# Two layer norms split and moved ahead of the stage barriers, GpSimd's casts put behind the first, and the mixer's context matrix taken per pair of heads

**Profiler page.** One profiled execution on the slowest core, in us unless ns is written; L12 is line 12 of the kernel. 1 busy time (PEld: TensorE's weight loads), 2 busy tenths in 40 slices (PEclk: granted clock), 3 DMA queues, 4 the chain that ended last, 5 costly groups with the idle time before them and its releaser, 6 DMA issues.

```text
span 1894.0 us, 28044 instructions
## 1 busy us (share of the span) xinstructions
PE 1675.4 (88%) x8475; PEld 918.8 (49%) x8475; DVE 1270.5 (67%) x3345; ACT 412.2 (22%) x992; POOL 928.5 (49%) x1130
## 2 busy tenths in 40 slices
PE   6999999998789995999997888989898888989867
PEld 4358777775344442444444443535344343434323
DVE  5469898895466114601235788887978888887854
ACT  2100000001210221100122333333343333333222
POOL 1037666664000451000001677777777777777774
PEclk9989999998789997999998899999999999999899
DMA  4000000002201676000003999999999999999996
GB/s 158 0 1 2 2 2 2 2 2 72 74 28 67 154 155 174 0 0 0 0 0 115 340 398 410 406 410 408 408 409 405 409 408 402 399 401 400 409 410 273
DMA packets 118876, 384.38 MB, mean 203 GB/s; under 512 B 14204, under 2 KB 19708, under 8 KB 118762
## 3 DMA queue, kind: packets, MB, share of 16 engines
q0 software_dynamic: 97536, 348.17, 48.3%
q1 hardware_dynamic: 21226, 34.70, 5.3%
HBM read 368.73 MB, written 14.09 MB: 202 GB/s over the span
## 4 chain that ended last, share of the span: by engine, by line
PE 55%; DVE 14%; DMA 11%; issue 5%; POOL 5%; ACT 2%; DVEq 1%; POOLq 0%; SPq 0%; ACTq 0%
PE PS L1857 13%; PE PS L1567 9%; DMA ARENA<-in_L_ffn_w_dram,WREG 7%; PE PS L1735 5%; PE PS L1544 4%; DVE ARENA L1351 3%; POOL ARENA L684 3%; PE PS L1674 2%; PE PS L1652 2%; PE PS L1826 2%; PE PS L1685 2%; PE PS L1619 2%; PE PS L1772 2%; PE PS L1723 2%; DMA XN<-in_L_ffn_w_dram,WREG 2%
## 5 line engine op out<-in xcount | busy, mean ns | idle before, releaser
L684 POOL DMA_INDIRECT ARENA<-in_L_ffn_w_dram,WREG x416 | 412.5, 992 | 425.8 <-DVE WREG L1325 290.4
L1857 PE MATMUL PS<-ARENA 128*128 128x512 f32 x832 | 395.5, 626 | 81.2 <-ACT ARENA L838 81.2
L838 ACT ACTIVATE ARENA<-ident,WREG 128x128 f32<-128x128 f32 x640 | 231.5, 396 | 522.5 <-DVE WREG L1360 323.2
L606 POOL TENSOR_TENSOR XNT<-WREG,wparts 128x128 bf16 x400 | 212.2, 552 | 219.6 <-issue 128.3
L1857 PEld LDWEIGHTS PS<-ARENA 128*128 128x128 f32 x832 | 162.1, 200 | 289.6 <-issue 169.0
L1567 PEld LDWEIGHTS PS<-XNT,WREG 128*128 128x128 bf16 x2800 | 165.9, 98 | 49.5 <-issue 44.3
L1567 PE MATMUL PS<-XNT,WREG 128*128 128x128 bf16 x2800 | 178.7, 220 | 2.7 <-POOL XNT L606 1.3
L1033 DVE TENSOR_SCALAR WREG<-iota,edgef,windows 128x1280 bf16<-128x1280 int16 x280 | 168.4, 661 | 10.4 <-PE PS L1567 10.4
L1351 DVE CUSTOM_DVE_ANT_0 ARENA<-wparts,ARENA 128x512 f32<-128x512 f32 x208 | 136.9, 691 | 47.1 <-DMA ARENA<-in_L_ffn_w_dram,WREG 46.9
L1351 DVE CUSTOM_DVE_ANT_0 ARENA<-edgef,ARENA 128x512 f32<-128x512 f32 x208 | 135.1, 690 | 33.9 <-DMA ARENA<-in_L_ffn_w_dram,WREG 33.7
L684 POOL DMA_INDIRECT XNT<-in_L_ffn_w_dram,WREG x112 | 109.3, 976 | 38.6 <-issue 31.3
(11 more groups left out here) (353 smaller groups left out, 2224.9 us busy)
## 6 DMA issues: line engine op xcount, KB each, us to landing
ARENA<-in_L_ffn_w_dram,WREG POOLq DMA_INDIRECT x416, 10.6
ARENA<-in_L_ffn_W_dram SPq DMA_DIRECT2D x12, 512.0 KB, 5.4
WREG<-in_L_mix_w_qkv_T_dram SPq DMA_DIRECT2D x1, 3072.0 KB, 9.9
X<-in_x_dram SPq DMA_DIRECT2D x2, 1280.0 KB, 7.6
norm_rows<-XN SPq DMA_DIRECT2D x10, 256.0 KB, 3.2
stream_rows<-X SPq DMA_DIRECT2D x10, 256.0 KB, 2.0
X<-stream_rows SPq DMA_DIRECT2D x10, 256.0 KB, 4.5
out_dram<-X SPq DMA_DIRECT2D x9, 256.0 KB
```

Source lines behind the costliest of these rows:

```text
L606: return pool.tensor_tensor(ohd[o].rearrange("p (q c) -> p q c", q=4), eq32[:, ds(b * WIN, WIN)].unsqueeze(1).to_broadcast([P, 4, WIN]), w ...
L684: pool.indirect_dma_start(slot[n % SLOTS], None, d["L1_ffn_w"], bass.IndirectOffsetOnAxis(ap=rowid[k][:, g:g + 1], axis=0)).then_inc(s_gat ...
L838: act.activation(diag[g % 4], ident[:, :], ACT.Copy, scale=vals[:, g:g + 1]).then_inc(s_dg, 1)
L1857: last = mm(bank(6 + k), diag[g % 4], slot[(t * GPT + g) % SLOTS][:, D:2 * D], start=g == 0, stop=g == GPT - 1)
```

**Old kernel.**

- time, median of 3 (lowest, highest): 1901.09 us (1896.24, 1901.55)
- profiled execution: own time, span: 1895.77 us, 1894.0 us
- TensorE busy, mean granted clock: 1675.4 us (88%), 0.949
- VectorE, ScalarE, GpSimd busy: 1270.5, 412.2, 928.5 us
- GpSimd's gather issues (L684): 640, of about 0.98 us each
- chain that ended last, by engine: TensorE 55%, VectorE 14%, DMA 11%, issue 5%, GpSimd 5%

**Task.**

```python
xn = _layernorm(x, axis=-1)                                      # norm 0
x = x + _L0_gnn_ref(xn, W, src, dst, edge_weight) + _L0_mix_ref(xn[None], ...)[0]
x = x + _L0_ffn_ref(_layernorm(x, axis=-1)[None], ...)[0]        # norm 1, then 8 experts
xn = _layernorm(x, axis=-1)                                      # norm 2
x = x + _L1_gnn_ref(xn, edge_index, 1250, alpha, W, b) + _L1_mix_ref(xn[None], w_qkv, w_out, gamma)[0]
x = x + _L1_ffn_ref(_layernorm(x, axis=-1)[None], ...)[0]        # norm 3, then 8 heads x 8 memory rows

def _L1_mix_ref(x, w_qkv, w_out, gamma):
    ...
    q = softmax(q, axis=-1) * scale; k = softmax(k, axis=-2)
    context = einsum('bhnd,bhne->bhde', k, v)
    out = einsum('bhde,bhnd->bhne', context, q)
    ...
    return gamma_layer_norm(einsum('bnh,dh->bnd', out, w_out), gamma)
def _L1_ffn_ref(...):
    ...                          # top-8 keys of each half, then the best 8 pairs: indices, scores
    inner = einsum('bd,bhkd->bhk', x, w_down[indices])
    return einsum('bhk,bhkd->bd', relu(inner) * softmax(scores), w_up[indices])
```

**Change tried.** Norm 1 goes in two parts. The first eight tiles get their variances and square roots while the last window is summed; tiles 0 to 3 are normed before that window's sum, tiles 4 to 7 during TensorE's last aggregation, and two transposes go ahead of that aggregation. Tiles 8 and 9 follow. The stage barrier is parted into an announcement and a wait, and the norm lies between them. GpSimd's ten casts wait for the whole norm. Norm 2 is parted in the same way (five tiles each), and its transposes go ahead of the three broadcasts on TensorE. The mixer's context is made, masked and multiplied per pair of heads; seven of the ten query transposes move behind the output matrix, the first output tiles or the first scores. Tile 0's queries are made for 2, 4 and 2 heads. VectorE hands over the memory values in fours.

```diff
+NORM_PARTS = [[(0, T)], [(0, T - 2), (T - 2, T)], [(0, T // 2), (T // 2, T)]]
...
+HALF = TK // 2
...
+        QUERY_PARTS = [[(0, range(0, 2)), (1, range(2, 6)), (0, range(6, 8))]]
+        QUERY_PARTS += [[(0, range(0, 4)), (1, range(4, 8))] for t in range(1, T)]
...
+        def stage_done(engine):
+            engine.drain().then_inc(stage_end, 1)
+
+        def stage_wait(engine, k):
+            engine.wait_ge(stage_end, 5 * (k + 1))
+
         def stage_barrier(engine, k):
 
-            engine.drain().then_inc(stage_end, 1)
-            engine.wait_ge(stage_end, 5 * (k + 1))
+            stage_done(engine)
...
+            pool.wait_ge(s_xn[1], 2 * T)
             with pool.Fori(0, T) as s:
                 pool.tensor_copy(A0[:, ds(s * NP, NP)], A1C[:, ds(s * NP, NP)]).then_inc(s_jc, 1)
...
-            def deviation(l, eps=epsc):
-                act.wait_ge(s_var[l], l + 1)
-                var = mv.rearrange("p (t c) -> p t c", c=2)[:, :, 1]
-                act.activation(rstd2, var, ACT.Sqrt, bias=eps).then_inc(s_sd[l], 1)
+            def deviation(l, part, eps=epsc):
+                first, end = NORM_PARTS[l][part]
+                act.wait_ge(s_var[l], sum(map(len, NORM_PARTS[:l])) + part + 1)
+                var = mv.rearrange("p (t c) -> p t c", c=2)[:, first:end, 1]
+                act.activation(rstd2[:, first:end], var, ACT.Sqrt, bias=eps).then_inc(s_sd[l], 1)
+
+            def transpose_copy(l, t):
+                act.wait_ge(s_xtp[l], T * l + t + 1)
+                act.activation(XNT3[:, :, P * t:P * t + P], bank(t % 2).rearrange("p (i c) -> p i c", i=KD),
+                               ACT.Copy).then_inc(s_xt[l], 1)
...
+            def keep_column_sums(w, k):
+                banks = PS[:, 1536 * k:1536 * k + NP].rearrange("p (s c) -> p s c", s=T)
+                act.wait_ge(s_win, w + 1)
+                act.activation(A1v[:, :, ds(w * WIN, WIN)], banks[:, :, 96:128], ACT.Copy).then_inc(s_wevac, 1)
+
+            with act.Fori(0, NW // 2 - 1) as pair:
                 for k in range(2):
-                    w = pair * 2 + k
-                    banks = PS[:, 1536 * k:1536 * k + NP].rearrange("p (s c) -> p s c", s=T)
-                    act.wait_ge(s_win, w + 1)
-                    act.activation(A1v[:, :, ds(w * WIN, WIN)], banks[:, :, 96:128], ACT.Copy).then_inc(s_wevac, 1)
-            stage_barrier(act, 1)
-            deviation(1)
-            transpose_copies(1)
+                    keep_column_sums(pair * 2 + k, k)
+            keep_column_sums(NW - 2, 0)
+            deviation(1, 0)
+            keep_column_sums(NW - 1, 1)
+            for t in range(2):
+                transpose_copy(1, t)
+            stage_done(act)
+            for t in range(2, 4):
+                transpose_copy(1, t)
+            deviation(1, 1)
+            for t in range(4, T):
+                transpose_copy(1, t)
+            stage_wait(act, 1)
...
-            deviation(2)
+            stage_done(act)
+            deviation(2, 0)
+            deviation(2, 1)
             transpose_copies(2)
+            stage_wait(act, 2)
...
+            def query_transpose_copy(t):
+                act.wait_ge(s_qt, t + 1)
+                act.activation(qT3[:, :, P * t:P * t + P], bank(t % 2).rearrange("p (j c) -> p j c", j=KD),
+                               ACT.Copy).then_inc(s_qtc, 1)
+
+            for t in range(3):
+                query_transpose_copy(t)
+
+            def head_queries(t, part):
+                b, heads = QUERY_PARTS[t][part]
+                act.wait_ge(s_q4, sum(map(len, QUERY_PARTS[:t])) + part + 1)
+                for h in heads:
+                    act.activation(qT4[:, P * h:P * h + P], bank(b, P, start=P * (h - heads[0])), ACT.Identity,
...
-                    final = t == T - 1 and h == PH - 1
-                    act.wait_ge(s_vals, t * PH + (h + 1))
+                    part = 1 if t == T - 1 and h == PH - 1 else HALF
                     for g in range(TK * h, TK * h + TK):
-                        if final:
-                            act.wait_ge(s_vals, t * PH + (h + 1) + (g - TK * h))
+                        if g % part == 0:
+                            act.wait_ge(s_vals, (t * GPT + TK * h) // HALF + (g - TK * h) // part + 1)
                         act.wait_ge(s_slot, t * GPT + (g + 1 + SLOTS - 4))
                         act.activation(diag[g % 4], ident[:, :], ACT.Copy, scale=vals[:, g:g + 1]).then_inc(s_dg, 1)
...
             mixer_output(0)
             mixer_deviation(0)
             mixer_output(1)
+            query_transpose_copy(3)
             stream_deviation(0)
+            for t in range(4, 7):
+                query_transpose_copy(t)
             norm_transpose(0, 0)
             mixer_deviation(1)
             stream_deviation(1)
             act.wait_ge(s_w4, 48)
             head_queries(0, 0)
+            for t in range(7, T):
+                query_transpose_copy(t)
             head_queries(0, 1)
+            head_queries(0, 2)
             norm_transpose(1, 1)
             head_queries(1, 0)
...
+            def variances(l, part):
+                first, end = NORM_PARTS[l][part]
+                for t in range(first, end):
                     last = v.bn_aggr(mv[:, 2 * t:2 * t + 2], stat[:, 6 * t:6 * t + 6])
                 last.then_inc(s_var[l], 1)
-                v.wait_ge(s_sd[l], l + 1)
-                link(v.reciprocal(rstd, rstd2))
-
-            def normalise(l):
-                with v.Fori(0, T) as t:
+
+            def reciprocals(l, part):
+                first, end = NORM_PARTS[l][part]
+                v.wait_ge(s_sd[l], sum(map(len, NORM_PARTS[:l])) + part + 1)
+                link(v.reciprocal(rstd[:, first:end], rstd2[:, first:end]))
+
+            def normalise(l, first, end):
+                with v.Fori(first, end) as t:
                     v.tensor_scalar(XN[:, ds(t * D, D)], X[:, ds(t * D, D)], mv[:, ds(t * 2, 1)], rstd[:, ds(t, 1)],
                                     ALU.subtract, ALU.mult).then_inc(s_xn[l], 1)
...
+            variances(1, 0)
+            reciprocals(1, 0)
+            normalise(1, 0, 4)
             sum_parts(NW - 1, 1)
-            for t in (T - 2, T - 1):
-                add_aggregate(t)
-                aggregate_statistics(t)
-            stage_barrier(v, 1)
-            deviations(1)
-            normalise(1)
+            add_aggregate(T - 2)
+            normalise(1, 4, T - 2)
+            aggregate_statistics(T - 2)
+            add_aggregate(T - 1)
+            aggregate_statistics(T - 1)
+            stage_done(v)
+            variances(1, 1)
+            reciprocals(1, 1)
+            normalise(1, T - 2, T)
+            stage_wait(v, 1)
...
+            for part in range(2):
+                v.wait_ge(s_xr[part], 16 * 5)
+                for t in range(5 * part, 5 * part + 5):
+                    last = row_statistics(t)
+                link(last)
+                variances(2, part)
+            stage_done(v)
+            for part in range(2):
+                reciprocals(2, part)
+                normalise(2, *NORM_PARTS[2][part])
+            stage_wait(v, 2)
...
+            def mask_context(j):
+                v.wait_ge(s_cx, j + 1)
+                v.tensor_tensor(ctxT[:, P * j:P * j + P], bank((6, 7, 2, 5)[j], P), bmask, ALU.mult).then_inc(s_cxc, 1)
+
+            def scale_output_matrix(j):
                 v.wait_ge(s_m1, j + 1)
                 v.tensor_scalar(M1[:, D * j:D * j + D], bank(3 + j % 2), ksum1[:, j:j + 1], None, ALU.mult).then_inc(s_m1c, 1)
+
+            mask_context(0)
+            mask_context(1)
+            mask_context(2)
+            scale_output_matrix(0)
+            mask_context(3)
+            for j in range(1, KD):
+                scale_output_matrix(j)
...
+                    part = 1 if t == T - 1 and h == PH - 1 else HALF
...
-                        if final:
+                        if (g + 1) % part == 0:
+                            lo, hi = g + 1 - part, g + 1
                             link(last)
-                            v.scalar_tensor_tensor(vals[:, g:g + 1], inner[:, g:g + 1], 0.0, soft[k][:, g:g + 1],
+                            v.scalar_tensor_tensor(vals[:, lo:hi], inner[:, lo:hi], 0.0, soft[k][:, lo:hi],
                                                    ALU.max, ALU.mult).then_inc(s_vals, 1)
-                    if not final:
-                        link(last)
-                        v.scalar_tensor_tensor(vals[:, TK * h:TK * h + TK], inner[:, TK * h:TK * h + TK], 0.0,
-                                               soft[k][:, TK * h:TK * h + TK], ALU.max, ALU.mult).then_inc(s_vals, 1)
...
+            pe.wait_ge(s_wevac, NW + 1)
+            pe.wait_ge(s_stf, NW + 1)
+            transposes(1, 0, 2)
             for s in range(T):
                 aggregate(T - 1, s)
-            stage_barrier(pe, 1)
-            transposes(1)
+            stage_done(pe)
+            transposes(1, 2, T)
+            stage_wait(pe, 1)
```

(142 more changed lines are left out.)

**Predicted.** The prediction placed three changed joints on the chain of waits: norm 1, norm 2, and the mixer's context to the first gather. 12 + 0 + 6 = 18 us off 1901.09 gave 1883 us, range 1874 to 1892.

**After the run.** The edit saved 1.2% of the run time.

The changed kernel took 1873.91 us (median of 4, 1872.53 to 1875.12) against 1899.16 us for the kernel before on the same chip (median of 4, 1896.24 to 1901.55): ratio 0.9877, 95% interval 0.9862 to 0.9892, so 1.2% faster. The profiled span fell from 1894.0 to 1870.8 us, by 23.2 us.

The account below looks back on a forecast made before the run.

Parts of the forecast that it names:

- The term for norm 1: Layer 0's last aggregation to the router: eight tiles normed before the aggregation ends, router 11 us earlier, 12 us with the clock.
- the clock: TensorE before the router's 11.03 us of products: less idling may add a little speed, bringing 11 us to 12 us.
- the eight transposes behind the aggregation: TensorE before the router: eight transposes at 0.86 us each, with their copies, end near 468.5 us.
- Norm 2 for 0 us: At norm 2: transposes start about 2.5 us earlier, but TensorE's broadcasts now follow them and cost as much; 0 us.
- The mixer and the last stage, 6 us: Mixer's context to the gathers: earlier output tile, smaller first query group and values in fours; 6 us in all.
- the first output tile: In the mixer: starts 5 us earlier than 1004.91 us, as three query transposes and their copies leave the way and masking overlaps.
- the later heads' queries: Mixer to last stage: behind three more transposes, they move up only 3 us, while the first gather moves 6 us.
- The fours: Last stage: values handed over in fours free the first slots 2.5 us sooner, where refills waited 22.7 us for TensorE.
- The feared side: 80 more small VectorE operations exposed in the last stage (20 us), later casts delaying the router's search: 1908 us; slower, chance 0.02.
- the gathers keep their pace: Last stage: behind the earlier start and sooner-freed slots, the gathers go on at their pace; no size of its own.

**Why the prediction was right, and where its terms missed.**

The prediction was 1883 us, 18 us off 1901.09, within 1874 to 1892, with norm 1 as the largest term. Measured were 25 us between the two medians on one chip (1899.16 to 1873.91 us). The ratio, 0.9877, times 1901.09 us is 1877.7 us, 23 us off: inside the range and 5 us faster than forecast. The 1873.91 us taken by themselves lie 0.1 us below it. The main cause and the order of the terms were right; two of the three terms were too small, and the third came out at nothing by another balance than the one foreseen.

**The main cause: the norm and its transposes between layer 0's last aggregation and the router.** Before, the ten tiles were normed behind the stage barrier, beside GpSimd's casts, in 12.64 us; now eight of them are normed ahead of the end of the aggregation, and two in 1.12 us after it. From the aggregation's last add to the router's broadcast products it took 34.99 us before and 20.58 after, 14.4 of the 23.2 us by which the profiled span fell. With this part of the change alone the kernel took 1885.11 us, ratio 0.9938 (0.9917 to 0.9958).

Two things held that stretch, and each can be removed by itself. With only the casts put behind the norm, the norm fell to 5.70 us, and the kernel took 1888.58 us, ratio 0.9947. The Trainium skill, "SBUF — State Buffer", section "Who interferes with whom", says that a VectorE tensor_scalar in a two-port mode and a GpSimd instruction exclude each other from the port pair they share, and one waits for the whole instruction of the other. The trace agrees that the two slow each other: a tile took 0.57 us alone and 1.26 us in the mean beside the casts, and a cast 1.36 us instead of 1.20. It does not show which mode VectorE was in, nor waits for whole instructions: beside the casts the tiles came every 1.39 us, where a cast (1.20 us) and a tile (0.57 us) one behind the other would be 1.77 us. With only the norm parted and the casts left where they were, in one execution of 1882.81 us, the stretch was 20.59 us, as short as with both. So in the whole change the parting does the work, and the wait of the casts adds nothing that shows: with eight tiles out of the way, the last two are ready, even at 1.03 us each, before TensorE comes to them.

**The term for norm 1, 12 us, was too small by 1.5 to 2.3 us in the traces.** The prediction took the router 11 us forward and allowed 1 us for the clock. The router's start came 12.6 us forward, although the aggregation's end came 0.9 us later (the two transposes ahead of it, predicted as 1 us). The mis-sized part is the eight transposes behind the aggregation, priced at 0.86 us each: that is their pace at half the clock (before, the last two copies stood 0.85 us apart), and they now came two every 1.41 us, 0.70 us each, at full clock. The router's products gave 2.3 us more, 8.75 instead of 11.03 us, and the stretch of the experts 0.8 us. Against that, the load of ScalarE's exponential table, 1.28 us, which ran under the router's products before (479.57 us), came behind the router's maximum (477.42 us) and took back about its own length. The timed runs with this part alone, 12 us off with an interval of 8 to 16, cannot tell 12 from 14.

The clock was under-priced, and idle time alone does not account for it. Before, TensorE had been idle for 6 of the 7 us ahead of its transposes and was granted half of the clock, 1.2 GHz, from 466 to 484 us, into the router's products; in the changed kernel it did not idle so and kept 2.4 GHz. With only the casts moved, TensorE idled 5.5 us ahead of its transposes, nearly as long as before, and began them at half the clock too, but it was back at 2.4 GHz by 475 us, ahead of the router's products, which took 8.76 us. What differed is how the transposes came: 20 of them within 4.55 us there, against groups of four with 0.27 us of idle time between them, 1.39 us apart, beside the casts.

The stretches of transposes and router products, of the kernel before, then after (from:to and length in us; busy us of PE, PEld, DVE, ACT and POOL; the mean granted clock, 1.00 for 2.4 GHz; DMA share; GB/s):

```profile
466.00:480.00 14.00, 11.09 (x41) 7.19 (x41) 13.15 (x27) 6.40 (x11) 10.51 (x8) 0.50 0.87 293
480.00:491.00 11.00, 10.63 (x24) 2.22 (x22) 0.32 (x3) 0.85 (x1) 0.00 (x0) 0.81 0.53 179
```

```profile
461.00:467.00 6.00, 4.38 (x32) 3.30 (x32) 4.42 (x22) 4.59 (x9) 3.36 (x7) 1.00 0.49 134
467.00:476.00 9.00, 8.75 (x24) 2.10 (x24) 0.39 (x6) 0.00 (x0) 9.00 (x9) 1.00 1.02 358
```

The same for the kernel with only the casts moved (transposes from 468.81 us, router from 478.00 us):

```profile
469.60:472.00 2.40, 2.38 (x12) 1.86 (x11) 2.33 (x5) 1.20 (x3) 0.00 (x0) 0.50 1.05 296
472.00:475.00 3.00, 2.58 (x16) 1.58 (x14) 2.74 (x11) 2.39 (x4) 0.84 (x1) 0.91 0.94 324
475.00:478.00 3.00, 1.88 (x12) 1.26 (x13) 1.01 (x13) 2.42 (x5) 3.00 (x4) 1.00 1.05 404
```

**Norm 2 for 0 us held, partly by luck.** The prediction said that transposes start about 2.5 us sooner and the broadcasts behind them cost as much. They started 2.3 us sooner (8.5 instead of 10.8 us after VectorE's first statistics of the reloaded stream), and the three broadcasts cost only 2.0 us behind the transposes, at full clock, against 3.9 us before. So layer 1's first product came 1.7 us sooner. But TensorE then made its first four products at half the clock, 3.66 us for four, and the 80 products took 36.2 instead of 34.6 us: 1.6 us went back. That loss stood nowhere in the prediction; it cancelled a gain on the transposes and broadcasts that was not expected either. This is read from the two traces alone: no kernel had norm 2's part by itself.

**The mixer and the last stage, 6 us, were under-counted.** The single steps came as said: the first output tile 5.1 us sooner against the work before it (5 predicted; seven query transposes left its way, where the prediction counted three, so the size is right on a wrong count), 1.1 us taken back by the query transposes and copies ahead of the first norm transpose (1 predicted), and the first gather 6.3 us sooner (6 predicted). The step that failed is that the later heads' queries, behind three more transposes, would let only 3 of these 6 us through: VectorE's first memory product came 5.8 to 6.2 us sooner. The queries for the other six heads ran at full clock, 48 products in 5.60 us, and TensorE began those scores at 1010.92 us, half a microsecond after VectorE's first row numbers (1010.42 us). VectorE paused for 1.1 us, not 3. With this part alone the kernel took 1890.89 us, ratio 0.9964 (0.9951 to 0.9976). The fours brought TensorE's first memory product from 5.7 to 3.3 us behind VectorE's (2.5 us predicted), and from VectorE's first product to the end the trace of the changed kernel is 2.6 us shorter than that of the kernel before; with eights in their place the changed kernel took 1877.36 instead of 1873.91 us, with ratios whose intervals overlap. So this term was 6 and came to about 9 us.

**The feared side did not show.** The prediction's slower way, 1908 us, had some 80 small VectorE operations exposed in full in the last stage, for 20 us, and the later casts delaying the router's search, for which it gave no price. The additional operations are there (84 instructions more on that engine), but the stage from VectorE's first product to the end became shorter, 838.2 to 835.6 us. VectorE still stood idle for 118 us in all in front of its products for gathers that had not landed (125 us before), so the small operations probably had room; this is argued, not shown. The casts were over at 477.04 us, ahead of the router's search, which began at 487.51 us.

**That the gathers keep their pace held, within 3 us.** From the first product of TensorE to the end it took 832.3 to 835.5 us in all seven kernels profiled, wherever it began. Between the first and the last gather's issue lay 841 us before and 844 us after. So most of the time saved ahead of the last stage reached the end: with the changed kernel all of it (832.3 us, 832.6 before), with norm 1's part alone all but 2.9 us, with the mixer's part alone all but 1.8 us. Each is one trace, and whether these last two are more than the spread between executions is not shown.

**What to carry to other kernels.**

Ask of each engine's work behind a barrier whether it needs the barrier: the part of a reduction or norm whose inputs are complete can be done while the last piece is still being summed, and here that was worth about half of a gain of 1.2%. If a VectorE operation shows far more than its usual duration (here 1.26 instead of 0.57 us), look for GpSimd at work in the same microseconds, and move the work that nobody waits for; but when two cures for one wait are put in together, measure each alone, since the second may then be worth nothing. Read the granted clock beside the work that stands ahead of TensorE's long products: 2.3 us of the gain at the router and the loss of 1.6 us behind norm 2 came out of it.

**What was not expected of the hardware.**

The gathers' time from issue to landing fell from 10.7 us (median; longest 14.3) to 6.6 us (longest 9.4) in the changed kernel, though the transfer share of the stage and the pace of issue stayed as they were; it was 7.9 us with eights in place of fours, and 10.6 to 11.6 us in the four kernels that had only a part of the change. From the last issue to the end of the kernel it was 20.7 us before and 15.2 after. What shortens the queue was not found: the mixer's part alone had 11.6 us, and the fours were not tried alone.

ScalarE's table load was put ahead of the wait for the router's maximum before (479.57 us, under the products), and behind it after. In the changed code a wait for the stage's end stands between the last copy and the exponential. In all four kernels with that wait the load came behind the maximum, and in all three without it the load ran under the products (477.97 us with only the casts moved, 479.59 us with the mixer's part alone). That may be why, but the four also share the parted norm, and the wait was not tried by itself.
